# Cross-attention: pairs of heads share 32 output rows of the product with V

## The diff under test

Each head of a pair now adds into the same 32 rows. V is kept as (V of head 0, zeros, V of head 1) for each pair. Head 0 takes as weights its own columns and the zeros, head 1 the zeros and its own columns, so the sum of both leaves each head its own 16 rows. 16 heads then fill two blocks of columns of 128 rows in the natural order, and `wo` is loaded as it lies in DRAM, with one transfer and no clearing ahead of it. The matmuls of a step run by chunk, then head of the pair, then pair. The spread of the inverse sums and the projection have two terms instead of four.

```diff
-        self.wo = view(early, at, HG, D)
+        self.wo = view(early, at, DC, D)
...
-            sp.wait_ge(wo_zero, 1)
-            for h in range(HG):
-
-                sp.dma_start(shared.wo[32 * h:32 * h + HD],
-                             dram["L0_xattn_wo"].rearrange("(j h r) n -> h r j n", h=HG, r=HD)[h]
-                             ).then_inc(wb_loaded, 16)
+            sp.wait_ge(delta_ready, QUADS)
+            sp.dma_start(shared.wo, dram["L0_xattn_wo"].rearrange("(c p) n -> p c n", p=P)).then_inc(wb_loaded, 16)
...
-                if q == QUADS - 1 and at == 1:
-                    pool.wait_ge(delta_ready, QUADS)
-                    pool.memset(shared.wo, 0.0).then_inc(wo_zero, 1)
...
-        v = sb("v", [P, 2, len(KCH), D + HD])
+        v = sb("v", [P, 2, len(KCH), PAIRS, 3, HD])
...
-        inv_wide = sb("inv_wide", [STEPS, HEADS, 32])
-        inv_sb = sb("inv_sb", [P, HG * STEPS])
-        oT = sb("oT", [P, HG, STEPS])
+        inv_wide = sb("inv_wide", [STEPS, HEADS, HD])
+        inv_sb = sb("inv_sb", [P, DC * STEPS])
+        oT = sb("oT", [P, DC, STEPS])
...
-            pool.memset(v[:, :, :, D:], 0.0).then_inc(consts, 1)
+            pool.memset(v[:, :, :, :, 1].rearrange("p s n m r -> p (s n m) r"), 0.0).then_inc(consts, 1)
...
-                seq.free(dve.tensor_tensor(v[0:rows, s, n, 0:D], seq.bank(name)[0:rows, 0:D], bv[0:rows], ALU.add), name)
+                heads = dict(m=PAIRS, i=PAIR // HD)
+                seq.free(dve.tensor_tensor(v[0:rows, s, n, :, 0::2],
+                                           seq.bank(name)[0:rows, 0:D].rearrange("p (m i r) -> p m i r", **heads),
+                                           bv[0:rows].rearrange("p (m i r) -> p m i r", **heads), ALU.add), name)
...
-                dve.tensor_tensor(oT[:].rearrange("p j t -> p (j t)"), o_ps[:, 0:HG * STEPS], inv_sb[:], ALU.mult
+                dve.tensor_tensor(oT[:].rearrange("p j t -> p (j t)"), o_ps[:, 0:DC * STEPS], inv_sb[:], ALU.mult
...
-                for h in range(HG):
-                    head = HG * jj + h
-                    for n, (_, rows) in enumerate(KCH):
-                        ins = pe.matmul(o_ps[32 * h:32 * h + 32, jj * STEPS:(jj + 1) * STEPS],
-                                        v[0:rows, s, n, head * HD:head * HD + 32],
-                                        pT[0:rows, j % 2, n, h * STEPS:(h + 1) * STEPS],
-                                        start=(n == 0), stop=(n == len(KCH) - 1))
+                c, at = jj // 2, PAIR * 2 * (jj % 2)
+                for n, (_, rows) in enumerate(KCH):
+                    for i in range(2):
+                        for m in range(2):
+                            pair, h = 2 * jj + m, 2 * m + i
+                            ins = pe.matmul(o_ps[at + PAIR * m:at + PAIR * (m + 1), c * STEPS:(c + 1) * STEPS],
+                                            v[0:rows, s, n, pair, i:i + 2].rearrange("p a r -> p (a r)"),
+                                            pT[0:rows, j % 2, n, h * STEPS:(h + 1) * STEPS],
+                                            start=(n == 0 and i == 0), stop=(n == len(KCH) - 1 and i == 1))
...
-                for j in range(HG):
+                for j in range(DC):
                     ins = pe.matmul(bank[:, j * STEPS:(j + 1) * STEPS],
-                                    inv_wide[:, HG * j:HG * (j + 1)].rearrange("p h r -> p (h r)"),
+                                    inv_wide[:, HEADS // DC * j:HEADS // DC * (j + 1)].rearrange("p h r -> p (h r)"),
...
-                for j in range(HG):
-                    ins = pe.matmul(bank[0:STEPS, 0:D], oT[:, j], wo[:, j], start=(j == 0), stop=(j == HG - 1))
+                for j in range(DC):
+                    ins = pe.matmul(bank[0:STEPS, 0:D], oT[:, j], wo[:, j], start=(j == 0), stop=(j == DC - 1))
```

More of the change, by code:

```diff
@@ L318, in stage_a @@
         xT_loaded = [sem(f"xT_loaded{i}") for i in range(2)]
-        x_loaded, wo_zero = sem("x_loaded"), sem("wo_zero")
+        x_loaded = sem("x_loaded")
         consts = sem("consts")
@@ L853, in wait @@
         eng.wait_ge(semaphore, value)
-NUM_WB = 8 + HG
+NUM_WB = 9
 def load_contexts(sp, dram, shared, ctx_loaded, b, s):
@@ L1090, in after @@
                 alone(pool)
-                pool.tensor_copy(inv_wide[:], inv[:].unsqueeze(2).to_broadcast([STEPS, HEADS, 32])).then_inc(wide_ready, 1)
+                pool.tensor_copy(inv_wide[:], inv[:].unsqueeze(2).to_broadcast([STEPS, HEADS, HD])).then_inc(wide_ready, 1)
                 wait(pool, mv_ready, seq.count(1, -1))
@@ L1136, in copy_inv @@
                 wait(act, o_ready, seq.count(1, -1))
-                seq.free(act.copy(inv_sb[:], seq.bank("R")[:, 0:HG * STEPS]), "R")
+                seq.free(act.copy(inv_sb[:], seq.bank("R")[:, 0:DC * STEPS]), "R")
             def copy_logits(seq):
```

## What the kernel has to compute

```python
qh = _split_heads(q @ wq + bq)          # q: (16, 100, 256), the output of the first block
kh = _split_heads(k @ wk + bk)          # k = v = ctx_1024: (16, 361, 256)
vh = _split_heads(v @ wv + bv)
logits = jnp.einsum('bhqd,bhkd->bhqk', qh, kh) / jnp.sqrt(16.0)
logits = logits + mask * -1000000000.0
attn = jax.nn.softmax(logits, axis=-1)
out = jnp.einsum('bhqk,bhkd->bhqd', attn, vh)
out = out.transpose(0, 2, 1, 3).reshape(q.shape[0], -1, D)
return out @ wo + bo
```

## The kernel as it stood

| | |
|---|---|
| median of 3 runs | 1319.23 us (1318.07 to 1324.84) |
| profiled execution, its own time | 1323.39 us |
| profiled execution, span | 1321.7 us |
| TensorE busy, whole span | 998.9 us (76%) |
| VectorE / ScalarE / GpSimd busy | 806.2 / 537.8 / 567.8 us |
| 720 to 760 us (stage B), busy in 40 us: TensorE, VectorE, ScalarE, GpSimd | 35.80, 28.65, 21.87, 11.34 us |
| granted TensorE clock there | 1.00 |

### Its profile

One profiled execution on the slowest core, in us unless ns is written; L12 is line 12 of the kernel. 1 busy time (PEld: TensorE's weight loads), 2 busy tenths in 40 slices (PEclk: granted clock), 3 DMA queues, 4 the chain that ended last, 5 costly groups with the idle time before them and its releaser, 6 DMA issues. The chain is left out here.

```text
span 1321.7 us, 18823 instructions
## 1 busy us (share of the span) xinstructions
PE 998.9 (76%) x5264; PEld 663.7 (50%) x5265; DVE 806.2 (61%) x1563; ACT 537.8 (41%) x1382; POOL 567.8 (43%) x356
## 2 busy tenths in 40 slices
PE   6377687768757677798898998998304999999930
PEld 2133343334323334577777777777302777766630
DVE  3779888978996993577677767677500211122136
ACT  3365435536532440365555555555101333333321
POOL 0569987998899792121221311321062000000036
PEclk9698898879988888899999989899656999999975
DMA  3911210320123003656556556456551111001013
GB/s 108 342 43 50 100 62 2 124 100 2 63 111 109 0 25 80 156 132 158 140 136 163 134 141 162 117 136 160 168 188 51 32 36 32 32 32 36 28 56 106
DMA packets 97404, 127.29 MB, mean 96 GB/s; under 512 B 29012, under 2 KB 88808, under 8 KB 97240
## 3 DMA queue, kind: packets, MB, share of 16 engines
q1 hardware_dynamic: 87336, 115.72, 30.3%
q0 software_dynamic: 4096, 6.57, 1.8%
q10 hardware_dynamic: 5936, 4.57, 1.0%
HBM read 97.33 MB, written 29.49 MB: 96 GB/s over the span
## 5 line engine op out<-in xcount | busy, mean ns | idle before, releaser
L833 PE MATMUL y_ps<-hb,ident 128*128 128x400 f32 x512 | 234.8, 598 | 141.6 <-POOL hb L490 116.6
L483 POOL TENSOR_TENSOR hb<-w,Bs 128x800 f32<-128x800 f32 x128 | 255.0, 2016 | 46.9 <-DVE w L742 46.9
L833 PEld LDWEIGHTS y_ps<-hb,ident 128*128 128x128 f32 x512 | 107.2, 223 | 256.0 <-POOL hb L490 154.9
L596 ACT ACTIVATE dA<-w,decay 128x400 f32<-128x400 f32 x256 | 142.1, 588 | 197.3 <-DVE hb L717 138.0
L1130 ACT ACTIVATE prob<-prob,nmx 100x361 f32<-100x361 f32 x256 | 150.6, 590 | 141.8 <-DVE nmx L1209 141.8
L1196 DVE CUSTOM_DVE_ANT_0 prob<-s_ps,early 100x361 f32<-100x361 f32 x256 | 126.1, 530 | 60.3 <-PE s_ps L1338 57.6
L1658 POOL DMA_INDIRECT hT<-ye,from_slot x32 | 32.6, 1018 | 279.1 <-DMA ye<-y_sb 269.7
L490 POOL TENSOR_TENSOR hb<-hb,Cs 128x800 f32<-128x800 f32 x64 | 127.5, 1993 | 47.5 <-DVE hb L709 47.1
L1091 POOL COPY inv_wide<-inv 100x512 f32<-100x512 f32 x16 | 9.8, 611 | 277.8 <-DVE inv L1217 277.8
L709 DVE TENSOR_TENSOR_SCAN dA<-dA,hb 128x800 f32<-128x800 f32 x64 | 116.2, 1815 | 14.5 <-ACT dA L596 11.4
L709 DVE TENSOR_TENSOR_SCAN hb<-dA,hb 128x800 f32<-128x800 f32 x64 | 116.0, 1813 | 5.8 <-POOL hb L483 5.2
(11 more groups left out here) (209 smaller groups left out, 1518.6 us busy)
## 6 DMA issues: line engine op xcount, KB each, us to landing
k<-k_parts SPq DMA_DIRECT2D x136, 180.5 KB, 3.6
Bs<-bc_rows SPq DMA_DIRECT2D x16, 800.0 KB, 4.2
Cs<-bc_rows SPq DMA_DIRECT2D x16, 800.0 KB, 6.1
k_parts<-k_sb SPq DMA_DIRECT2D x68, 180.5 KB, 3.1
w<-in_L_ffn_W SPq DMA_DIRECT2D x16, 512.0 KB, 4.8
w<-in_L_ffn_W SPq DMA_DIRECT2D x8, 1024.0 KB, 11.9
q<-q_parts SPq DMA_DIRECT2D x68, 100.0 KB, 3.6
early<-in_ctxT SPq DMA_DIRECT2D x18, 361.0 KB, 4.8
```

Of the source, the lines that this page charges most:

```text
L483: pool.tensor_tensor(hb[:, V % HB_RING], du[:, q % 2, half(gp)], Bs[:, n].unsqueeze(1).to_broadcast([P, HALF, QT]), ALU.mult).then_inc(dbu ...
L596: ins = act.activation(dA[V % 2][:, i * QT:(i + 1) * QT], delta[:, q % 2, g], ACT.Exp, scale=decay[:, g, n:n + 1])
L833: ins = pe.matmul(y_ps[i][:, 0:QT], ident[:], hb[:, V % HB_RING, i], start=(n == 0), stop=(n == STATES - 1))
```

## On the chip

Change in run time: +0.82%.

The changed kernel takes 1333.14 us (median of 4 runs, 1331.18 to 1334.29), the kernel before beside it 1321.52 us (4 runs, 1318.07 to 1324.84). The ratio is 1.0082, with a 95% interval of 1.0054 to 1.0109. The profiled execution of the changed kernel took 1332.27 us, its span is 1330.5 us, against 1323.39 and 1321.7.

The account below looks back on a forecast made before the run. TensorE was taken to bound each sequence up to the second key product, the key transfers after it. About 8 us from the spread and 2 us after the last sequence summed to 10 us, order open; forecast 1309 us, range 1298 to 1316.

Parts of the forecast that it names:

- the projection's saved 1 us: Projection behind the second key product, hidden by the key transfers: halving its 1.97 us only lengthens the wait, gaining nothing.
- The spread of the inverse sums: Eight instructions, 1.03 us, ahead of the second key product where TensorE sets the time: halved, saving 0.5 to 0.6 us.
- The 8 us: Total predicted from the shorter spread of the inverse sums: 0.5 to 0.6 us off each of 15 sequences.
- The sum: Predicted total saving of 10 us, mainly about 8 us from the spread and about 2 us after the last sequence.
- about 2: After the last sequence, nothing covers TensorE: spread and projection savings both count, with the shorter normalisation about 2 us.
- open point: Matmul order in the product with V: two alternating blocks of 32 rows might speed or slow its 24 instructions.
- way to slower: Alternation loses the narrow products' advantage: 2.3 us each, 30 us added against 10 saved, 1339 us; chance of slower 0.06.
- the 20%: Possible speedup of each product with V from more alternation; two products a sequence on the path would give 8 us more.

## Afterwards

### Why the prediction was wrong

**The main cause.** The prediction was 1309 us, faster by 1%; the measured times are 1333.14 us against 1321.52 us. The change takes TensorE work out of a stretch behind which TensorE waits for the keys. Its idle time there grew from 1.37 to 2.59 us a sequence, and its granted clock fell to 1.2 GHz behind every such wait: 15 low stretches in the attention stage instead of 8, a mean clock of 0.90 instead of 0.96. The low clock lies on the next sequence's path. Two runs show it from both sides. Leaving out half of the projection in the kernel before, and nothing else, gave a clock of 0.89 and the same loss (ratio 1.0082). Filling the idle time of the changed kernel with 2.3 us of useless matmuls per sequence raised the clock to 0.99 and made it 0.56% faster than the kernel before (1319.18 against 1325.74 us), where without them it was 0.82% slower.

**The step that failed** is that the projection's saved 1 us "should come back as a longer wait for the keys, from 1.5 to 2.5 us, and give nothing". The wait came out at 2.59 us, near what was said, but in part by luck: TensorE has 0.80 us less work in that stretch (11.98 to 11.18 us), and 0.3 us of the longer wait comes from the stretch being longer, which the prediction did not have. That the wait is free was wrong: idle time of TensorE has a price in its clock. The profile before had the sign of it: apart from the first, sequences took 23.5 to 24.1 us where the clock held and 24.5 to 26.1 us where it fell. The prediction priced every stretch at the full clock.

**The price of the low clock.** In a sequence TensorE works almost without a break from its first scores to the second key product, the matmuls of the second half of the next sequence's keys. On this way each microsecond at the low clock cost 0.4 us in four kernels: 0.90 us over the full-clock path for 2.23 us at low clock in the kernel before, 2.07 for 5.11 in the changed one, 2.19 for 5.55 in the kernel before with half the projection, and 2.15 for 5.38 in the changed one with the projection issued twice.

**The spread of the inverse sums** was to take 0.5 to 0.6 us off the path per sequence. It took 0.45 us (1.03 to 0.58 us); with two shorter products with V the path at full clock went from 10.13 to 9.58 us. The 8 us that this was to bring did not come even with the gap filled in both kernels: 1319.18 us with the change, 1320.72 us without, 0.1% apart. The path to the second key product was then only 0.33 us shorter with the change (10.23 against 10.56 us), as in six turns TensorE came to a product with V earlier than ScalarE's copy of its operand and waited 0.4 to 0.6 us; and the stretch behind the key product was 0.31 us longer (14.25 against 13.94 us).

**The sum, redone with what was measured**, for 15 turns. Clock: the path to the key product took 11.65 us where 9.58 us were possible, against 11.03 where 10.13 were: 15 x (2.07 - 0.90) = 17.6 us more. Spread and products with V: 15 x 0.55 = 8.3 us less. The stretch behind the key product: 15 x (13.82 - 13.50) = 4.8 us more. Together 14.1 us, and the first scores of the first and the last sequence stand 381.9 us apart in the trace instead of 367.9. All outside these turns became 5.2 us shorter (948.6 against 953.8 us), where the prediction had about 2. This is not shown to be the change's doing, as in the two filled kernels that part takes 951.6 and 951.5 us. The difference of the spans is 8.8 us.

**The order of the matmuls** was the prediction's open point and its way to slower: the alternation of two blocks of rows might make a product take 2.3 us. That price did not come. The product of a step took 1.23 us instead of 1.31 us. It was a gain, smaller than the 20% that the prediction mentioned, and with the gap filled this order ran at the full clock and was not slower.

**A known pattern.** The Trainium skill, "TensorE: Matmul & The Clock Gate", section "HAM oscillation — how this bites in real kernels", describes a matmul kernel that waits for a transfer at the end of each tile, loses the clock there and starts every next tile cold. This case's trace agrees in the main: the product with V took 2.21 us behind a wait of 2.54 us and 1.23 us later in the same sequence. It differs in that most of the waits, of 2.1 to 3.5 us, are shorter than the 3 to 5 us of that kernel, and that the next sequence still started at the full clock, which fell 1.3 us after the wait had ended (first scores at 709.21 us, low clock from 710.5 us).

**What stays open.** No clean threshold was found: in the kernel before, three of five waits between 1.65 and 1.83 us were followed by a low stretch, and so were waits of 0.78, 0.82 and 1.32 us; behind waits of 2.1 us and more in the changed kernel it always fell. The work that was removed is also not the whole of the longer wait. With the projection issued twice in the changed kernel the wait stayed at 2.23 us and the time 1.1% above the kernel before. With the spread issued twice as well, which gives TensorE all its old instructions, the wait was 1.98 us, the clock 0.90 and the time still 0.72% above. Part of it is known: TensorE is busy for 0.23 us less behind the key product than in the kernel before (11.75 against 11.98 us), and two shorter products with V are 0.16 us of that. The rest is the stretch itself, 13.50 us in the kernel before and 13.82 us in the changed one. Most of that lies in the transfers: the store of the keys took 4.58 us from issue to landing on average instead of 4.31 us, and in the kernel before with its gap filled, on another chip, 4.58 us too. Why it took longer was not isolated, so how much of the gap the new order, the copies of V and the loads make stays open.

### What to carry to other kernels

Before taking work off TensorE, ask where it will stand idle instead and what comes behind the gap: work that is removed ahead of a wait for a transfer does not shorten the wait's end, and can cost the clock for the stretch behind it. Read the granted clock per stage and per turn, and compare turns in which it held with turns in which it fell. The difference (here 23.5 to 24.1 against 24.5 to 26.1 us) is the price of a gap; closing it brings less, as the next limit shows up: with the gaps filled, turns took 24.5 us on average in both kernels. A few spare matmuls ahead of the wait are a cheap test for this, and here even a gain in both kernels (0.56% and 0.38%).

### What the runs showed of the hardware beyond that

Matmuls that write 32 rows of PSUM overlap more when they go to different blocks of rows. 24 instructions of 100 columns took 1.23 us with two blocks alternating, 1.31 us with six in a row for each of four blocks, and 1.95 us with twelve in a row for each of two. The last is 81 ns each (1.95 / 24), closer to the 96 ns that the wide key product's pace of 0.96 ns a column would give; the first is 51 ns. In windows of 0.1 us of the trace, whose ends of matmuls are modelled, 8 matmuls were in flight in the alternating order. In the block-after-block order there were 4 for most of the time, and up to 8 where the block changes. The Trainium skill, "TensorEngine Tiling (Array Packing)", section "Key Properties", says that different tiles can load weights and multiply in parallel; these three times agree.
